# Expert results weighted in the expert stage and added by the scatters into one row per token, in five result buffers

### What does this kernel compute?

```
h = sum over chunks of 16 tokens of x * softmax(x @ W.T + b)         # (8, 512, 128): 4096 tokens
h = h + attention(layernorm(h))
x = layernorm(h).reshape(4096, 128)
shared = sum over 2 experts of (silu(x @ sWg) * (x @ sWu)) @ sWd
top_w, top_i = top_k(softmax(x @ Wr), 6);  top_w = top_w / sum(top_w)   # of 64 experts
gate = zeros(4096, 64), with top_w at top_i
routed = sum over e of ((silu(x @ Wg[e]) * (x @ Wu[e])) @ Wd[e]) * gate[:, e]
h = h + shared + routed + x
```

### What was edited?

Routing writes the six weights, in place of the six places, into the row that it scatters to `xs`, and one number more, the token's. In the expert stage VectorE picks the expert's weight out of the row and multiplies it into the results as it copies them from PSUM; ScalarE's copy is gone. The scatters of tile n of a group go to result buffer n with an add, into the token's row, and each waits for the one before it into the same buffer. The second half of a mixed tile goes to a second part of buffer 3, so there are five parts of 4096 rows. They are set to zero by four transfers at the start of the attention stage. The combine loads five rows per token, by 80 transfers of 128 KB in place of 16 of 768 KB, and adds them without weights.

```diff
@@ -279,8 +279,8 @@
 NG = BLOCKS // GR
 NMIX = NE // 2
 ALONE = BLOCKS - NMIX
-ROW = D + 2 * K
-PLACE0 = BLOCKS * P
+ROW = D + 2 * K + 1
+PLACE0 = P
 
 
...
@@ -457,11 +459,15 @@
 
     def on_sp_first(sp):
 
-        sp.wait_ge(made, 7)
+        sp.wait_ge(made, 8)
         firsts = xs.rearrange("(e r) d -> r e d", r=REGION)[0:P]
         for e in range(0, NE, 16):
             sp.dma_start(firsts[:, e:e + 16, :], zeros[:, :].unsqueeze(1).to_broadcast([P, 16, ROW]))\
               .then_inc(blanked, 16)
+        for y in ys:
+            t = y.shape[0] // P
+            sp.dma_start(y.rearrange("(t p) d -> p t d", p=P), blank[:, :].unsqueeze(1).to_broadcast([P, t, D]))\
+              .then_inc(emptied, 16)
 
     def on_sp(sp):
         sp.wait_ge(planned, 8)
...
@@ -1023,6 +1029,7 @@
                 if b == 0:
                     pool.wait_ge(*blanked)
                 pool.wait_ge(noted, b * 2 + 2)
+                pool.wait_ge(weighed, b + 1)
                 pool.wait_ge(slotted_int, b + 1)
             nc.gpsimd.indirect_dma_start(
                 out=xs, out_offset=bass.IndirectOffsetOnAxis(ap=sli[:, q, k:k + 1], axis=0),
@@ -1191,8 +1198,8 @@
             dve.wait_ge(tsummed, b + 1)
             nc.vector.reciprocal(trec[:, :], tsum[:, :]).then_inc(tinv, 1)
             dve.wait_ge(tinv, b + 1)
-            nc.vector.tensor_tensor(wts[:, b * (TJ * K):(b + 1) * (TJ * K)].rearrange("p (j k) -> p j k", j=TJ),
-                                    ex[:, :, :], trec[:, :].unsqueeze(2).to_broadcast([P, TJ, K]), ALU.mult)\
+            nc.vector.tensor_tensor(rows[:, q, :, D + K:D + 2 * K], ex[:, :, :],
+                                    trec[:, :].unsqueeze(2).to_broadcast([P, TJ, K]), ALU.mult)\
               .then_inc(weighed, 1)
 
         def s4f(b, q):
...
@@ -1265,9 +1272,10 @@
                                                 sem("e_silu_ok"), sem("e_hidden_ok"))
     hid_T, hid_copied, down_mm, out_copied = (sem("e_hid_T"), sem("e_hid_copied"), sem("e_down"),
                                               sem("e_out_copied"))
-    stored = [sem(f"e_stored{n}") for n in range(2)]
-    found, placed_k, placed, offed, dested = (sem("e_found"), sem("e_placed_k"), sem("e_placed"),
-                                              sem("e_offed"), sem("e_dested"))
+    stored = [sem(f"e_stored{n}") for n in range(GR)]
+    found, placed_k, placed, shared, dested = (sem("e_found"), sem("e_placed_k"), sem("e_placed"),
+                                               sem("e_shared"), sem("e_dested"))
+    parted = sem("e_parted")
 
     order = [(3, "a"), (2, "a"), (2, "b"), (3, "b"), (1, "a")]
 
...
@@ -1319,7 +1327,7 @@
             if g == 0:
                 entered(sp)
             need(sp, rows_T, g - 1)
-            need(sp, placed_k, g - 1)
+            need(sp, placed, g - 1)
             for n in range(GR - is_mixed(g)):
                 sp.dma_start(xb[:, q, n, :], xs[bass.ds(rows[n], P), :]).then_inc(loaded[q], 16)
         pipeline(s1a=load)
...
@@ -1329,18 +1337,21 @@
         if g == 0:
             entered(act)
         need(act, rows_T, g - 1)
-        need(act, placed_k, g - 1)
+        need(act, placed, g - 1)
         act.dma_start(xb[lo, q, GR - 1, :], xs[bass.ds(rows[0], HP), :]).then_inc(loaded[q], 16)
         act.dma_start(xb[hi, q, GR - 1, :], xs[bass.ds(rows[1], HP), :]).then_inc(loaded[q], 16)
 
     def on_pool(pool):
         def store(g, q):
+            if g == 0:
+                pool.wait_ge(mem["emptied"], 16 * GR)
+            pool.wait_ge(dested, g + 1)
             pool.wait_ge(out_copied, g + 1)
-            pool.wait_ge(dested, g + 1)
             for n in range(GR):
+                need(pool, stored[n], 16 * g)
                 pool.indirect_dma_start(
-                    out=ys, out_offset=bass.IndirectOffsetOnAxis(ap=dest[:, q, n:n + 1], axis=0),
-                    in_=yb[:, q, n, :], in_offset=None).then_inc(stored[q], 16)
+                    out=ys[n], out_offset=bass.IndirectOffsetOnAxis(ap=dest[:, q, n:n + 1], axis=0),
+                    in_=yb[:, q, n, :], in_offset=None, compute_op=ALU.add).then_inc(stored[n], 16)
         pipeline(s3b=store)
 
     def on_pe(pe):
...
@@ -1416,15 +1427,10 @@
                                      ACT.Silu).then_inc(silu, 1)
             return step
 
-        def copy_out(g, q):
-            act.wait_ge(down_mm, g + 1)
-            need(act, stored[q], 16 * GR * (g // 2))
-            nc.scalar.activation(yb[:, q].rearrange("p n d -> p (n d)"), psY[:, :], ACT.Copy)\
-              .then_inc(out_copied, 1)
         act.wait_ge(mem["planned"], 8)
         for g in range(2):
             load_halves(act, g, g)
-        pipeline(s1a=copy_rows, s2a=gate(0), s2b=gate(1), s3b=copy_out)
+        pipeline(s1a=copy_rows, s2a=gate(0), s2b=gate(1))
 
     def on_dve(dve):
         def multiply(m):
...
@@ -1446,21 +1452,33 @@
                                     tiles(tile_eb).unsqueeze(2).to_broadcast([P, GR, K]), ALU.is_equal)\
               .then_inc(found, 1)
             dve.wait_ge(found, g + 1)
-            need(dve, placed, g)
-            nc.vector.tensor_tensor(at_e[:, :, :], is_e[:, :, :], xb[:, q, :, D + K:ROW], ALU.mult)\
+            need(dve, shared, g)
+            nc.vector.tensor_tensor(at_e[:, :, :], is_e[:, :, :], xb[:, q, :, D + K:D + 2 * K], ALU.mult)\
               .then_inc(placed_k, 1)
             dve.wait_ge(placed_k, g + 1)
+            if is_mixed(g):
+                nc.vector.tensor_scalar(xb[hi, q, GR - 1, ROW - 1:ROW], xb[hi, q, GR - 1, ROW - 1:ROW], float(N), None,
+                                        ALU.add).then_inc(parted, 1)
+            need(dve, out_copied, g - 1)
+            nc.vector.tensor_reduce(share[:, q, :], at_e[:, :, :], AX.X, ALU.add).then_inc(shared, 1)
+
+            dve.wait_ge(shared, g + 1)
+            need(dve, parted, min(g + 1, NMIX))
             need(dve, dested, g - 1)
-            nc.vector.tensor_reduce(place[:, q, :], at_e[:, :, :], AX.X, ALU.add).then_inc(placed, 1)
-
+            nc.vector.scalar_tensor_tensor(out=place[:, q, :], in0=share[:, q, :], scalar=0.0,
+                                           in1=xb[:, q, :, ROW - 1], op0=ALU.is_gt, op1=ALU.mult).then_inc(placed, 1)
+
+        def index_places(g, q):
             dve.wait_ge(placed, g + 1)
-            nc.vector.scalar_tensor_tensor(out=off[:, q, :], in0=place[:, q, :], scalar=0.0, in1=tiles(nowhere),
-                                           op0=ALU.is_equal, op1=ALU.mult).then_inc(offed, 1)
-
-        def index_places(g, q):
-            dve.wait_ge(offed, g + 1)
-            need(dve, stored[q], 16 * GR * (g // 2))
-            nc.vector.tensor_tensor(dest[:, q, :], place[:, q, :], off[:, q, :], ALU.add).then_inc(dested, 1)
+            for n in range(GR):
+                need(dve, stored[n], 16 * (g - 1))
+            nc.vector.tensor_scalar(dest[:, q, :], place[:, q, :], nowhere[:, 0:1], None, ALU.max).then_inc(dested, 1)
+
+        def weigh_out(g, q):
+            dve.wait_ge(down_mm, g + 1)
+            nc.vector.tensor_tensor(yb[:, q], psY.rearrange("p (n d) -> p n d", n=GR),
+                                    share[:, q, :].unsqueeze(2).to_broadcast([P, GR, D]), ALU.mult)\
+              .then_inc(out_copied, 1)
 
         def copy_hidden(g, q):
             dve.wait_ge(hid_T, g + 1)
...
@@ -1471,11 +1489,11 @@
                 nc.vector.tensor_copy(hA[:, q, lo], psH[:, n:n + HP]).then_inc(hid_copied, 1)
                 nc.vector.tensor_copy(hB[:, q, hi], psH[:, n + HP:n + P]).then_inc(hid_copied, 1)
             index_places(g, q)
-        pipeline(s1a=find_places, s2a=multiply(0), s2b=multiply(1), s3a=copy_hidden)
+        pipeline(s1a=find_places, s2a=multiply(0), s2b=multiply(1), s3a=copy_hidden, s3b=weigh_out)
 
     def left(eng):
-        for q in range(2):
-            eng.wait_ge(stored[q], 16 * GR * (NG // 2))
+        for n in range(GR):
+            eng.wait_ge(stored[n], 16 * NG)
 
...
@@ -1483,29 +1501,30 @@
 def combine(nc, mem, sem, ctx, ys, out, banks, entered):
 
 
-    res, wts, ident, arena = mem["hT"], mem["wts"], mem["ident"], mem["arena"]
+    res, ident, arena = mem["hT"], mem["ident"], mem["arena"]
     pairs = TILES // 2
-    ys_v = ys[PLACE0:PLACE0 + N * K, :].rearrange("(n j p k) d -> n p j (k d)", j=2, p=P, k=K)
+    NY = GR + 1
+    parts = [y[PLACE0 + h * N:PLACE0 + (h + 1) * N, :] for y in ys for h in range((y.shape[0] - PLACE0) // N)]
+    ys_v = [y.rearrange("(n j p) d -> n p j d", j=2, p=P) for y in parts]
     out_v = out.rearrange("b t d -> (b t) d").rearrange("(n j p) d -> n p j d", j=2, p=P)
-    yg = arena[:, 0:pairs * 2 * K * D].rearrange("p (n j k d) -> p n j k d", n=pairs, j=2, k=K)
+    yg = arena[:, 0:pairs * NY * 2 * D].rearrange("p (n y j d) -> p n y j d", n=pairs, y=NY, j=2)
     acc = res[:, :].rearrange("p (n j d) -> p n j d", n=pairs, j=2)
     ps = [banks[7], banks[5]]
```

(77 more changed lines are left out.)

### What did one profiled run look like?

One profiled execution on the slowest core, in us unless ns is written; L12 is line 12 of the kernel. 1 busy time (PEld: TensorE's weight loads), 2 busy tenths in 40 slices (PEclk: granted clock), 3 DMA queues, 4 the chain that ended last, 5 costly groups with the idle time before them and its releaser, 6 DMA issues.

```text
span 1020.4 us, 17472 instructions
## 1 busy us (share of the span) xinstructions
PE 822.1 (81%) x3870; PEld 554.4 (54%) x3870; DVE 708.9 (69%) x2020; ACT 539.8 (53%) x1170; POOL 688.3 (67%) x734
## 2 busy tenths in 40 slices
PE   6999999999367888878778876338888887887838
PEld 3555555555233554545445534227777776666637
DVE  3999999999698879889787663614444444444448
ACT  4777777777166665756656632113333333333348
POOL 3999999999710127677776677736777777777720
PEclk9999999999669989999999897759999999998969
DMA  5433433442160001111111139223444444444269
GB/s 197 152 123 127 156 128 123 139 148 82 40 142 0 1 9 51 41 40 43 45 43 41 46 131 423 104 67 100 111 111 111 108 108 108 112 111 106 78 252 343
DMA packets 82458, 112.30 MB, mean 110 GB/s; under 512 B 12368, under 2 KB 53712, under 8 KB 81360
## 3 DMA queue, kind: packets, MB, share of 16 engines
q1 hardware_dynamic: 63952, 80.69, 24.8%
q0 software_dynamic: 13312, 28.47, 8.4%
q10 hardware_dynamic: 5120, 2.30, 1.2%
HBM read 76.28 MB, written 35.13 MB: 109 GB/s over the span
## 4 chain that ended last, share of the span: by engine, by line
POOL 19%; PE 18%; issue 13%; DVE 11%; ACT 8%; DMA 2%; ACTq 1%; POOLq 0%; SPq 0%; DVEq 0%
POOL ys L1341 9%; POOL xs L1027 9%; PE ps_out L1370 5%; DVE hT L1521 3%; PE ps_ln_out L1393 2%; DVE arena L1086 2%; POOL ln_rstd L1003 2%; DVE arena L1089 1%; ACTq L1286 1%; PE ps_out L779 1%; PE ps_out L1365 1%; PE ps_out L1367 1%; ACT wide L942 1%; ACT arena L892 1%; ACT arena L902 1%
## 5 line engine op out<-in xcount | busy, mean ns | idle before, releaser
L1341 POOL DMA_INDIRECT ys<-wide,e_dest x224 | 214.6, 958 | 88.9 <-issue 54.9
L1027 POOL DMA_INDIRECT xs<-scatter_rows,r_slot_int x192 | 196.4, 1023 | 76.3 <-issue 53.6
L208 POOL TENSOR_TENSOR x_weighted<-x_T,x_exp 128x512 f32<-128x512 f32 x128 | 163.1, 1275 | 27.9 <-ACT x_exp L200 27.9
L162 PE MATMUL ps_logit<-x_T,tok_wT_sb 128*128 128x512 f32 x256 | 131.7, 597 | 0.0
L1370 PE MATMUL ps_out<-arena,wide 128*128 x384 | 104.0, 413 | 29.3 <-ACT half_x_hi L1406 20.6
L1414 ACT ACTIVATE wide<-ps_out 128x256 f32<-128x256 f32 x112 | 42.7, 383 | 130.5 <-PE ps_out L1370 100.6
L154 PEld LDWEIGHTS ps_xT<-ident,x_in 128*128 128x128 f32 x512 | 64.6, 142 | 76.1 <-issue 75.6
L180 ACT ACTIVATE x_T<-ps_xT 128x512 f32<-128x512 f32 x128 | 76.4, 597 | 53.1 <-PE ps_xT L154 53.1
L1370 PEld LDWEIGHTS ps_out<-arena,wide 128*128 128x128 f32 x384 | 72.8, 202 | 51.6 <-issue 43.0
L170 PE MATMUL ps_logit<-x_max_bias,x_minus 128*128 128x512 f32 x192 | 98.6, 595 | 0.9 <-ACT x_max_bias L187 0.9
L233 DVE TENSOR_REDUCE x_max<-ps_logit 128x32 f32<-128x512 f32 x128 | 87.5, 683 | 13.8 <-PE ps_logit L162 13.7
(11 more groups left out here) (252 smaller groups left out, 1806.9 us busy)
## 6 DMA issues: line engine op xcount, KB each, us to landing
x_in<-in_x SPq DMA_DIRECT2D x32, 1024.0 KB, 5.3
e_rows<-xs SPq DMA_DIRECT2D x192, 70.0 KB
arena<-ys SPq DMA_DIRECT2D x16, 768.0 KB, 15.2
arena<-in_gu SPq DMA_DIRECT2D x4, 2048.0 KB
xs<-p_zeros SPq DMA_DIRECT2D x4, 1120.0 KB, 12.7
arena<-in_down SPq DMA_DIRECT2D x4, 1024.0 KB
ys<-wide,e_dest POOLq DMA_INDIRECT x224
xs<-scatter_rows,r_slot_int POOLq DMA_INDIRECT x192
```

The lines of the kernel that those rows point to most:

```text
L162: nc.tensor.matmul(psL[v % R][:, :], wT[:, :], xT[:, v, :], start=True, stop=True)\
L208: nc.gpsimd.tensor_tensor(xe[:, v % R, :], xT[:, v, :], ex[:, v % R, :], ALU.mult)\
L1027: nc.gpsimd.indirect_dma_start(out=xs, out_offset=bass.IndirectOffsetOnAxis(ap=sli[:, q, k:k + 1], axis=0), in_=rows[:, q, k // K, :], in_ ...
L1341: pool.indirect_dma_start(out=ys, out_offset=bass.IndirectOffsetOnAxis(ap=dest[:, q, n:n + 1], axis=0), in_=yb[:, q, n, :], in_offset=None ...
```

### How long did it take before?

| | before |
|---|---|
| time, median of 3 | 1022.77 us |
| profiled execution: time, span | 1022.23 us, 1020.4 us |
| PE, DVE, ACT, POOL busy | 822.1, 708.9, 539.8, 688.3 us |
| scatters into `ys` (L1341), 224 | 214.6 us busy on POOL |
| scatters into `xs` (L1027), 192 | 196.4 us busy on POOL |
| `ys` loads of the combine | 16 of 768 KB, 15.2 us to landing |
| mean granted TensorE clock | 0.926 |

### What did the forecast say?

The prediction took GpSimd's scatters to bound the expert stage and DMA transfers of 512 B rows the combine: 1022.8 + 1 (last landing) + 1 (weights) + 8 (combine) = 1033 us, range 1020 to 1078.

### Faster or slower?

The kernel now needs 15.7% more time.

The changed kernel takes 1182.47 us (median of 4), 1022.05 us before in the same comparison: a ratio of 1.1575, 95% interval 1.1545 to 1.1606. It is slower by 160 us, and 104 us above the upper end of the forecast range.

What follows compares the result with a forecast made beforehand.

Steps and rivals of the forecast that it cites:

- What bounds the expert stage: Expert stage: GpSimd's four scatters per group set the pace at 5.06 us, and VectorE has room for the moved weighting.
- "+0" for an adding scatter's issue: Expert stage: an adding scatter costs GpSimd the same 0.96 us as a plain one, so the stage stays as long, +0.
- 20% more as a risk at 43 us: Expert stage, named risk: an adding scatter with 20% more GpSimd time adds 43 us; no chance of its own.
- Landing time: Expert stage: an adding scatter may take about 4.2 us to land, nearly twice a plain one's 2.24, unseen.
- The +1 us for the last landing: End of the expert stage: the last adding scatter lands later than a plain one, +1 us.
- The weights before the scatters, +1 us: Before the last batch's first scatter: weights must be ready earlier, some short VectorE steps, +1 us.
- The combine, +8 us: Combine: 512 B rows at about 259 GB/s need about 49 us plus 2, where the stage took 42: +8 us.
- The clearing, off the path: Attention stage: clearing the result buffers, 10.8 MB, goes out ahead of its scatters and adds no time.

### Why was the prediction wrong?

**Main cause.** The scatters that add occupy GpSimd for 1553 ns each, where the plain ones took 958. GpSimd was the engine that set the pace of the expert stage, at four scatters per group with 0.30 us between them, so all of it went into the time: 224 x 0.595 = 133 us of the 160. With the add GpSimd issued almost without a break: 415.9 us from the first scatter's start to the last one's end, where 224 x (1.553 + 0.30) is 415.1. Two runs show the cause from both sides. The changed kernel without the add took 1052.75 us, and its expert stage was 303.8 us long, against 303.3 before the change and 435.0 with it. The kernel before with the add alone (and its result buffer cleared) took 1156.23 us, 133.7 more. The other 27 us are the attention stage (+16.2) and the combine (+11.2).

**What bounds the expert stage: right.** The forecast read that GpSimd's issuing of scatters sets the pace and that VectorE has room for the weighting. With the add out, VectorE did all its new work and the stage was as long as before. In the kernel before, the 224 scatters took 284.8 us from the first one's start to the last one's end, and 224 x (0.958 + 0.30) is 281.8.

**"+0" for an adding scatter's issue: wrong, and this is the step that failed.** The forecast took 0.96 us from a plain scatter for an operation that no row of the kernel before contained. The runs showed 1.553 us in its place, 133 us over 224 scatters. The forecast knew where such a difference would go, and named 20% more as a risk at 43 us; it was 62%. The range ended at 1078 us, too low for a term of which nothing was known and that counts 224 times on the bounding engine.

**Landing time: not what cost the time, but the bound itself was not tested.** The forecast held that an adding scatter could land up to some 4.2 us after its issue begins before anything waits, with 5.06 us from one scatter to the next one into the same buffer. The median landing was 3.3 us and the longest 4.7, but the scatters into one buffer were now 7.43 us apart. GpSimd waited 3.4 us in all for landings. VectorE waited 238 us for them, behind a GpSimd that hardly paused. The kernel before with the add alone, where GpSimd itself waits for no landing before a scatter, lost as much in its expert stage (435.3 us long). The +1 us for the last landing was right: 3.30 us in place of 2.24.

**The weights before the scatters, +1 us: wrong in size, 16.2 us.** In the changed kernel a batch's first scatter waits for the weights, which it now carries. The forecast counted that delay once, for the last of the 8 batches. The runs show it adding up from batch to batch. In the attention pipeline the scatters of a batch stand in GpSimd's queue between small steps of the next batch's normalization, so a later start delays that step, and with it the next batch's routing. The first scatter of batch 1, counted from 0, came at 415.17 us before and 422.95 after, that of batch 5 at 579.20 and 594.13. From batch 0 to batch 7 the first scatter was late by 4.0, 7.8, 9.9, 11.9, 15.1, 14.9, 16.1 and 16.2 us, so nearly all of it arose in the first five batches. With the weights kept apart, at their old place in VectorE's order and unwaited for, the kernel took 1166.3 us, 16.2 less, and the first expert rows were loaded at 676.0 us, against 675.1 before the change. That the delay is carried on through GpSimd's queue is read from the order of the work; the run shows the sum only, for the wait and the place in the order together.

**The combine, +8 us: 11.2 measured, and by another limit.** The forecast's own terms, 12.6 MB at 259 GB/s and 2 us for the first landing against 42, give 8.6. It had the transfers bound by their rows of 512 bytes at 259 GB/s, and said that issue doesn't bind first, since one transfer can be issued in 0.36 us. That was the shortest issue, not the usual: SyncE took 42.07 us for 80, 0.53 us each, and then 8.92 us for the 16 stores, which stand behind all loads in its queue. With two pairs in one transfer, the same bytes in the same rows, the combine fell from 53.2 to 45.3 us and its loads ran at 280 GB/s with the DMA engines full, where 80 transfers had run at 238 GB/s and a DMA share of 0.83. So the limit that the forecast named exists, at a higher rate, and lies just behind the issue. VectorE's saving never reached the path: VectorE was busy for 20.45 of the 42.11 us of the loads. The Trainium skill, in DMA: Bandwidth & Descriptors, section Issuing engines are not separate DMA queues, says that the time to initiate a transfer is usually small beside the transfer. For one transfer the trace agrees, with 0.53 us of issue against 2.7 us to landing; for 80 in a row on one queue the issues added up to 42.07 us and set the time.

**The clearing, off the path: right.** Clearing 27 MB in the kernel before, in the run with the add alone, moved the first expert load by 1.7 us, and with the weights kept apart the changed kernel, which clears 10.8 MB, had it at 676.0 us against 675.1.

### What carries over to other kernels?

Before a transfer changes its kind, as from a plain scatter to an adding one here, on an engine that sets the pace, measure one such instruction on that engine: the price is paid as often as the instruction is issued, and what was saved in the combine did not give it back. Merge the operands of a later sum only if the merging instruction is off the path; here five loaded rows per token in place of six, and ScalarE's multiplications, were bought with 133 us of GpSimd. When one long transfer becomes many short ones, count them by the usual issue time of the queue (here 0.53 us) and look at what stands behind them in it. Issues without a pause at a DMA share below 1 (0.83 here), with a short landing (2.7 us here), point to the issue and not the DMA engines as the limit.

### What did the runs show of the hardware?

- An indirect scatter of 128 rows of 512 bytes occupied GpSimd for 958 ns, with an add for 1553 ns; with an add and 256 bytes a row for 1553 ns, with an add and 64 rows for 1409 ns. The Trainium skill, in DMA: Bandwidth & Descriptors, section SWDGE vs HWDGE vs iDMA, says that descriptors of transfers issued from GpSimd are computed by software on it. No run shows what that software does more for an add; the trace shows that the time follows the kind of instruction more than its size.
- An adding scatter landed 3.3 us after its issue began (median), the plain ones of the run without the add 2.2.
- The packets changed as well. The queue of GpSimd's transfers (packets, MB, share of the 16 DMA engines) in the pages of before, after, of the run with half the bytes and of the one with half the rows:

```profile
q0 software_dynamic: 13312, 28.47, 8.4%
```

```profile
q0 software_dynamic: 38400, 28.57, 17.3%
```

```profile
q0 software_dynamic: 38400, 21.23, 13.6%
```

```profile
q0 software_dynamic: 24064, 21.23, 11.6%
```

  The 416 scatters of before are 32 packets each on average. Taking 32 for each of the 192 plain ones, an adding scatter is 144 packets with 128 rows and 80 with 64: one per row and 16 more, and half the bytes a row leave it at 144. GpSimd's time doesn't follow them in proportion: 64 packets fewer saved 0.144 us, while the 112 more of an add came with 0.595.
- TensorE's granted clock was 0.84 to 0.97 in stretches of 50 us of the expert stage after, in which it was busy for 31 to 35 us. Before, it was 1.00 from 690 to 890 us, with 40 to 44 us busy of 50. Without the add it was at 1.00 again from 740 to 940 us. No cost of it shows here: GpSimd's scatters followed each other at 0.30 us all the same.
